# Local attention layers: softmax rows scaled on GpSimd and turned by the identity, and the last FFN tile's two halves in one matmul tile

### Which function is being tuned?

```python
def _layer(x, wqkv, qs, ksc, wo, lg, lb, w1, b1, w2, b2):
    h = shift_token(x)
    q, k, v = jnp.split(h @ wqkv, 3, axis=-1)
    ...
    sim = jnp.einsum('bhwid,bhwjd->bhwij', bq, bk)     # a window of 128 rows sees itself and the window before
    sim = jnp.where(mask, -jnp.finfo(sim.dtype).max, sim)
    attn = jax.nn.softmax(sim, axis=-1)
    out = jnp.einsum('bhwij,bhwjd->bhwid', attn, bv)
    ...
    x = x + o @ wo
    h = layernorm(shift_token(x)) * lg + lb
    a, g = jnp.split(h @ w1 + b1, 2, axis=-1)          # w1 is 256 x (2 * 682)
    h = a * jax.nn.gelu(g, approximate=False)
    x = x + h @ w2 + b2
    return x
```

### Which lines change?

In the local layers GpSimd no longer builds diagonals: it multiplies each unit's exponents (2 x 256, or 2 x 128 columns) in place by their inverse denominators, and TensorE turns them with a transpose by the identity. VectorE now computes the inverses of pair s-1 ahead of the maxima of pair s. The last tile of the first FFN product (42 columns of each half) is laid out as one weight tile of 128 columns, the second half beginning at column 64, so that one group of matmuls makes both; ScalarE reads the gate from partitions 64 to 105 of the same bank. Its weights and bias come with four more DMAs per layer.

```diff
-        w_1 = sb("c_w_1", [P, DC, 2 * HID])
+        FULL, TAIL = (JC - 1) * P, HID - (JC - 1) * P
+        w_1 = sb("c_w_1", [P, DC, 2 * FULL + P])
...
-                                 (w_1[:, :, :], io["L1_ffn_w1"][l].rearrange("(c p) n -> p c n", p=P)),
+                                 (w_1[:, :, 0:FULL], rows_1(l, 0, FULL)),
+                                 (w_1[:, :, FULL:2 * FULL], rows_1(l, HID, HID + FULL)),
+                                 (w_1[:, :, 2 * FULL:2 * FULL + TAIL], rows_1(l, FULL, HID)),
+                                 (w_1[:, :, 2 * FULL + 64:2 * FULL + 64 + TAIL], rows_1(l, HID + FULL, 2 * HID)),
+                                 (b1_tail[64:64 + TAIL, :, :], io["b1_cols"][l][0:TAIL]),
...
-            def diagonal(it, u):
-
+            def scale_rows(it, u):
+
+                w = P * nk(u)
+                rows = pr[:, u % 6, 0:2 * w].rearrange("p (h n) -> p h n", h=2)
                 pool.wait_ge(inv_ready.s, inv_ready.at(it, u // 2 + 1))
-                if u >= DIAGS:
-                    pool.wait_ge(p_turned.s, p_turned.at(it, u - DIAGS + 1))
-                else:
-                    pool.wait_ge(p_turned.s, p_turned.at(it, 0))
-                pool.tensor_tensor(diag[:, u % DIAGS, :, :], bc(W["ident"][:, :].unsqueeze(1), [P, 2, P]),
-                                   bc(inv[:, u, :].unsqueeze(2), [P, 2, P]), ALU.mult).then_inc(diag_ready.s, 1)
+                pool.tensor_tensor(rows, rows, bc(inv[:, u, :].unsqueeze(2), [P, 2, w]), ALU.mult)\
+                    .then_inc(pr_ready.s, 1)
...
                 inverses(it, 0)
                 for s in range(AHEAD, PAIRS + TURN_LAG):
+                    if s <= PAIRS:
+                        inverses(it, s - 1)
                     if s < PAIRS:
                         maxima(it, s)
-                    if s <= PAIRS:
-                        inverses(it, s - 1)
                     take_p(it, s - TURN_LAG)
...
+                    if j < JC - 1:
+                        act.activation(gl[:, j % 2, :], ps_s[:, pair(j) + 1, :], ACT.Gelu, bias=b1_cols[:, 1, j:j + 1])\
+                            .then_inc(gl_ready.s, 1)
+                    else:
+                        act.activation(gl[0:m, j % 2, :], ps_s[64:64 + m, pair(j), :], ACT.Gelu, bias=b1_tail[64:64 + m, 1, JC - 1:JC])\
+                            .then_inc(gl_ready.s, 1)
...
                 for u in (2 * s, 2 * s + 1):
-                    pe.wait_ge(diag_ready.s, diag_ready.at(it, u + 1))
+                    pe.wait_ge(pr_ready.s, pr_ready.at(it, u + 1))
                     if u >= 2:
                         pe.wait_ge(pt_ready.s, pt_ready.at(it, u - 1))
                     for k in range(2 * nk(u)):
-                        last = pe.matmul(ps_t[:, u % 2, k * P:(k + 1) * P], pr[:, u % 6, k * P:(k + 1) * P],
-                                         diag[:, u % DIAGS, k // nk(u), :], start=True, stop=True)
+                        last = pe.transpose(ps_t[:, u % 2, k * P:(k + 1) * P], pr[:, u % 6, k * P:(k + 1) * P],
+                                            W["ident"][:, :])
                     last.then_inc(p_turned.s, 1)
...
-                    for a in range(2):
+                    for a in range(2 if j < JC - 1 else 1):
+                        at = a * FULL + j * P if j < JC - 1 else 2 * FULL
                         for k in range(DC):
-                            last = pe.matmul(ps_s[0:m, pair(j) + a, :], w_1[:, k, a * HID + j * P:a * HID + j * P + m],
-                                             hT[:, k, :], start=(k == 0), stop=(k == DC - 1))
+                            last = pe.matmul(ps_s[:, pair(j) + a, :], w_1[:, k, at:at + P], hT[:, k, :],
+                                             start=(k == 0), stop=(k == DC - 1))
```

More of the change, by code:

```diff
@@ L1396, in local_attention_layers @@
     AHEAD, TURN_LAG, PV_LAG = 2, 2, 3
-    DIAGS = 4
     with ExitStack() as ctx:
@@ L1413, in local_attention_layers @@
         b2_row = sb("c_b2_row", [P, D])
+        b1_tail = sb("c_b1_tail", [P, 2, JC])
         qk_scale = sb("c_qk_scale", [P, 2, HD])
@@ L1443, in local_attention_layers @@
         inv = sb("c_inv", [P, UNITS, 2])
-        diag = sb("c_diag", [P, DIAGS, 2, P])
         tiny = sb("c_tiny", [P, 2, NH])
@@ L1469, in local_attention_layers @@
         s_t = ctx.enter_context(nc.semaphore("c_tables"))
-        w_in = S("c_w_in", 16 * 10)
+        w_in = S("c_w_in", 16 * 14)
         rot_ready = S("c_rot_ready", 3)
@@ L1496, in local_attention_layers @@
         inv_ready = S("c_inv_ready", PAIRS)
-        diag_ready = S("c_diag_ready", UNITS)
+        pr_ready = S("c_pr_ready", UNITS)
         oT_ready = S("c_oT_ready", IC)
@@ L1550, in _, with rows_1 @@
                 sp.dma_start(dst, src).then_inc(s_t, 16)
+            def rows_1(l, a, b):
+                return io["L1_ffn_w1"][l][:, a:b].rearrange("(c p) n -> p c n", p=P)
             def layer(l):
                 sp.wait_ge(xo_ready.s, xo_ready.at(l * NB, 0))
-                sp.wait_ge(s_c, 12)
+                sp.wait_ge(s_c, 13)
                 for dst, src in ((w_qkv[:, :, :], io["L1_ffn_wqkv"][l].rearrange("(c p) n -> p c n", p=P)),
                                  (w_o[:, :, :], io["L1_ffn_wo"][l].rearrange("(c p) n -> p c n", p=P)),
-                                 (w_1[:, :, :], io["L1_ffn_w1"][l].rearrange("(c p) n -> p c n", p=P)),
+                                 (w_1[:, :, 0:FULL], rows_1(l, 0, FULL)),
[3 more added lines that the diff above has]
+                                 (b1_tail[64:64 + TAIL, :, :], io["b1_cols"][l][0:TAIL]),
                                  (w_2[:, 0:JC - 1, :], io["L1_ffn_w2"][l, 0:(JC - 1) * P, :].rearrange("(c p) n -> p c n", p=P)),
@@ L1595, in _ @@
             pool.memset(w_2[:, JC - 1, :], 0.0).then_inc(s_c, 1)
+            pool.memset(w_1[:, :, 2 * FULL:2 * FULL + P], 0.0).then_inc(s_c, 1)
             pool.memset(down[:, :], 0.0).then_inc(s_c, 1)
@@ L1600, in _ @@
             pool.tensor_copy(mask[:, :], mask32[:, :]).then_inc(s_c, 1)
-            pool.wait_ge(s_c, 10)
+            pool.wait_ge(s_c, 11)
             pool.affine_select(out=down[:, :], in_=down[:, :], compare_op=ALU.not_equal, fill=1.0,
@@ L1606, in _ @@
                                base=P - 1, pattern=[[1, P]], channel_multiplier=-1).then_inc(s_c, 1)
-            pool.wait_ge(s_c, 12)
+            pool.wait_ge(s_c, 13)
             def turn_heads(n, t):
@@ L1668, in body @@
                 for u in range(UNITS):
-                    diagonal(it, u)
+                    scale_rows(it, u)
                 if more:
@@ L1691, in _ @@
         def _(dve):
-            dve.wait_ge(s_c, 12)
+            dve.wait_ge(s_c, 13)
             dve.wait_ge(s_t, 48)
@@ L1831, in _ @@
         def _(act):
-            act.wait_ge(s_c, 12)
+            act.wait_ge(s_c, 13)
             def take_x(l, n):
@@ L1917, in body @@
                         act.wait_ge(hid_ready.s, hid_ready.at(it, j - 1))
-                    act.activation(gl[0:m, j % 2, :], ps_s[0:m, pair(j) + 1, :], ACT.Gelu, bias=b1_cols[0:m, 1, j:j + 1])\
-                        .then_inc(gl_ready.s, 1)
+                    if j < JC - 1:
[4 more added lines that the diff above has]
+                            .then_inc(gl_ready.s, 1)
                     if more and j >= JC - TT:
@@ L1932, in _ @@
         def _(pe):
-            pe.wait_ge(s_c, 12)
+            pe.wait_ge(s_c, 13)
             def turn(dst, src, k):
@@ L2091, in body @@
                 for j in range(JC):
-                    m = jj(j)
                     if j >= 2:
```

### What did one profiled run look like?

How to read it: one execution, slowest core, us unless ns; L and a number is a source line. 1 busy time by engine, 2 the same in 40 slices (tenths; PEclk the granted TensorE clock), 3 DMA queues, 4 the chain that set the end, 5 groups by cost and what they waited for, 6 DMA issues and landing times. The chain is left out here.

```text
span 4057.9 us, 50744 instructions
## 1 busy us (share of the span) xinstructions
PE 3422.8 (84%) x16940; PEld 2020.1 (50%) x16940; DVE 2641.3 (65%) x3666; ACT 1653.9 (41%) x4077; POOL 1504.0 (37%) x973
## 2 busy tenths in 40 slices
PE   2668787787877785989999689999999699999998
PEld 1324243343434343556665456666665356666665
DVE  6798898989798985666665455555554355555553
ACT  1554545454544542445554423333333133333332
POOL 1545555554545453000000044444443244444441
PEclk8888888887989888888888789999999899999999
DMA  1220202020202100000000100000000100000000
GB/s 44 94 89 11 89 10 89 10 89 10 89 32 78 56 38 24 19 23 21 16 16 16 62 15 16 16 16 16 16 16 11 65 16 21 21 21 21 21 16 16
DMA packets 76172, 137.74 MB, mean 34 GB/s; under 512 B 6370, under 2 KB 65846, under 8 KB 67910
## 3 DMA queue, kind: packets, MB, share of 16 engines
q1 hardware_dynamic: 67654, 128.46, 8.8%
q10 hardware_dynamic: 8448, 8.39, 0.6%
HBM read 115.34 MB, written 21.50 MB: 34 GB/s over the span
## 5 line engine op out<-in xcount | busy, mean ns | idle before, releaser
L902 PE MATMUL ps_y<-hb,ident 128*128 128x512 f32 x1024 | 593.0, 712 | 223.0 <-DVE hb L602 222.9
L492 POOL TENSOR_TENSOR hb<-bcB,du 128x1024 f32<-128x1024 f32 x256 | 603.1, 2369 | 380.8 <-PE ps_y L902 377.3
L592 DVE TENSOR_TENSOR_SCAN ps_dA<-ps_dA,hb 128x1024 f32<-128x1024 f32 x256 | 585.8, 2288 | 90.8 <-POOL hb L492 56.9
L902 PEld LDWEIGHTS ps_y<-hb,ident 128*128 128x128 f32 x1024 | 212.1, 222 | 506.4 <-DVE hb L602 300.0
L2099 PE MATMUL c_ps_s<-c_hT,c_w 128*128 128x512 f32 (+1 forms) x768 | 349.6, 603 | 17.2 <-DVE c_hid L1815 15.4
L1231 ACT ACTIVATE b_pr<-b_ps_s,b_negmax 128x256 f32<-128x256 f32 (+1 forms) x512 | 263.3, 525 | 244.0 <-DVE b_negmax L1162 243.2
L1637 POOL TENSOR_TENSOR c_diag<-ident,c_inv 128x256 f32<-128x256 f32 x256 | 151.4, 612 | 567.6 <-DVE c_inv L1749 566.0
L1866 ACT ACTIVATE c_pr<-c_ps_s,c_negmax 128x256 f32<-128x256 f32 (+1 forms) x512 | 221.8, 445 | 310.4 <-DVE c_negmax L1744 310.4
L725 ACT ACTIVATE ps_dA<-delta,a_neg 128x511 f32<-128x511 f32 x512 | 329.3, 674 | 0.6
L602 DVE TENSOR_TENSOR hb<-ps_dA,bcC 128x1024 f32<-128x1024 f32 x256 | 312.2, 1219 | 5.2
L1744 DVE TENSOR_REDUCE c_negmax<-c_ps_s 128x2 f32<-128x512 f32 (+1 forms) x256 | 147.8, 619 | 210.4 <-PE c_ps_s L1987 209.7
(11 more groups left out here) (233 smaller groups left out, 6352.3 us busy)
## 6 DMA issues: line engine op xcount, KB each, us to landing
bcB<-bc_scratch SPq DMA_DIRECT2D x32, 1024.0 KB, 4.5
bcC<-bc_scratch SPq DMA_DIRECT2D x32, 1024.0 KB, 6.5
c_x<-stream_scratch SPq DMA_DIRECT2D x16, 512.0 KB, 4.8
c_xr<-stream_scratch SPq DMA_DIRECT2D x16, 512.0 KB, 4.3
xn<-in_x_dram SPq DMA_DIRECT2D x8, 512.0 KB, 6.9
xr<-in_x_dram SPq DMA_DIRECT2D x8, 512.0 KB, 3.8
x_scratch<-xr SPq DMA_DIRECT2D x8, 512.0 KB, 2.9
b_x<-x_scratch SPq DMA_DIRECT2D x8, 512.0 KB, 3.9
```

The lines of the kernel that those rows point to most:

```text
L492: pool.tensor_tensor(hb[:, s % RING, :, :], bcB[:, states(g), :], bc(du[:, c % 2, :].unsqueeze(1), [P, NG, T]), ALU.mult)\
L592: dve.tensor_tensor_scan(flat(h_all), flat(h_all), flat(tile), 0.0, ALU.mult, ALU.add)\
L902: last = pe.matmul(ps_y[:, :], W["ident"][:, :], hb[:, r % RING, i, :], start=False, stop=(g == GROUPS - 1 and i == NG - 1))
```

### How fast was the old version?

| | |
|---|---|
| time, median of 3 | 4060.12 us (4054.41 to 4060.67) |
| profiled execution | 4059.69 us, span 4057.9 us |
| TensorE (PE) busy | 3422.8 us, 84% |
| VectorE (DVE) busy | 2641.3 us, 65% |
| ScalarE (ACT) busy | 1653.9 us, 41% |
| GpSimd (POOL) busy | 1504.0 us, 37% |
| PE busy in 2450 to 2650 us, local layers | 195.76 of 200 us, granted clock 1.00 |
| DVE, ACT, POOL busy there | 102.33, 67.51, 82.44 us |

### Faster or slower?

Faster: a run takes 3.1% less time than it did.

The changed kernel takes 3933.01 us (median; 3931.43 to 3934.79) against 4058.64 us of the kernel before timed beside it: ratio 0.9692, 95% interval 0.9675 to 0.9709, 125.6 us less. The prediction said 3931 us. The profiled execution spans 3933.0 us (4057.9 before).

What follows compares the result with a forecast made beforehand. The prediction took TensorE to set the pace where the change acts: 4060 less 113 us of turning and 28 us of tail, plus 12 us of waits, gave 3931 us, range 3900 to 3985 us.

Steps and rivals of the forecast that it cites:

- TensorE sets the pace in the local layers: Where the change acts: TensorE busy 195.76 of 200 us at full granted clock, other engines little more than half busy.
- A full pair's turning goes from 2.05 to 1.04 us, 113 us in all: Local layers' turning on TensorE: 16 passes become eight transposes per full pair, about 7.1 us per sequence, 113 us over 16.
- The FFN tail halves, 28 us: Last tile of the first FFN product: four products of 512 columns become two, saving 1.78 us per sequence, 28 us in all.
- GpSimd's multiply takes 0.95 to 1.2 us a unit and hides behind a lag of two pairs: GpSimd in local layers: work per full unit grows from 0.61 us, about 2.2 us a pair in a 3.6 us step.
- rival of 2.5 us a unit and 4085 us: In-place multiply on GpSimd sets 5.0 us per pair against 4.6, about 4085 us less the tail; slower was given 0.03.
- The last pair waits for GpSimd's rows, 12 us in all: Each sequence's last pair follows its exponents closely and may wait 0.5 to 1 us, about 12 us over 16 sequences.
- VectorE's inverses ahead of its maxima cost nothing: VectorE's reordering should cost it nothing as long as a pair's exponents end before the next scores.
- lag of two pairs to hide in: GpSimd's about 2.2 us a pair, in a step of 3.6 us instead of 4.6, has two pairs' lag to hide in.

### Why was the prediction right, and where its terms were off?

The prediction said 3931 us, within 3900 to 3985 us; measured were 3933.0 us. (A pass of the loop is one sequence; its attention is eight pairs of units, of which pairs 0 and 4 have half the columns, and a unit is one tile of 128 queries for two heads.) The main cause is that each softmax row tile is turned in one pass of TensorE instead of two, on the engine that sets the pace, and it is shown: with only the transposes replaced by ordinary matmuls with the identity, everything else kept, the kernel took 4029.0 us, 96 us more, and had 1792 matmul passes in the turning again instead of 896. The rest is the FFN tail: alone it took the kernel from 4058.6 to 4025.6 us.

- **TensorE sets the pace in the local layers.** Right. It is busy 99.43 of 101.65 us in a pass before and 90.98 of 93.70 us after, so matmul passes that fall away shorten the loop by what they took, but for small waits. The granted clock was 1.00 in both passes, though half of the turning's passes were gone.

- **A full pair's turning goes from 2.05 to 1.04 us, 113 us in all.** Right in kind, a little large. From start to start it went from 1.98 to 1.02 us, 0.96 us a pair and not 1.01 (the group of transposes that the prediction measured by took 0.97 us from start to start before, 2516.66 to 2517.63 us), and the first pair of a pass is no such case, since its second unit still waits for GpSimd: it went from 1.12 to 0.84 us. Six times 0.96, the other half pair's 0.51 (1.09 to 0.58 us) and 0.28 are 6.55 us a pass, 105 us. The Trainium skill ("TensorE: Matmul & The Clock Gate", Terms) gives a transpose mode four times faster for FP32. The trace shows two times, from one matmul with a diagonal to one transpose of a 128x128 f32 tile: two passes became one of the same length, 283 and 282 ns in flight.

- **The FFN tail halves, 28 us.** Right, perhaps slightly small: 33.0 us with the tail alone, and 30.8 us as its share of the full change (3963.8 - 3933.0), each from medians of runs that differ by 3 to 8 us among themselves. Start to start it saves 3.56 - 1.72 = 1.84 us, 29 us over 16 sequences, and the gelu and the transposes behind it made TensorE wait nowhere new.

- **GpSimd's multiply takes 0.95 to 1.2 us a unit and hides behind a lag of two pairs.** Right: 1.04 us a full unit, 2.04 us a pair in a step of 3.65 us; the lag is that TensorE turns a pair two steps after its scores. Cutting the multiply to two columns a unit gave only 9.7 us, so little of it was not hidden. The rival of 2.5 us a unit and 4085 us did not come about. The Trainium skill ("GPSIMD Engine Reference", Key points) warns that GpSimd shares its SBUF interfaces with VectorE, with contention where VectorE's instruction is in a two-port mode or has two inputs in SBUF. No run here shows that case: the maxima and the copies that VectorE does beside the multiply read one tile each, in PSUM, and the maxima took a mean of 619 ns before, after, and with the multiply cut.

- **The last pair waits for GpSimd's rows, 12 us in all.** This step failed, in place and in size. The last pair waited 0.17 us in two of the 16 passes and not at all in the others, and the waits for GpSimd's rows were 12.1 us where those for the diagonals had been 13.0. New are 7 us, and nearly all of them are at the turning of pair 6, which follows a half-size weighing and finds VectorE's copy of pair 5 unfinished (0.45 us, once a pass).

- **VectorE's inverses ahead of its maxima cost nothing.** True, but this step missed what the move does. With the order of before the changed kernel took 3956.9 us, 24 us more. The inverses of a pair then come 1.7 us later against TensorE, GpSimd's 2.04 us follow them, and the turning waits for the rows (38.1 us of waits for rows and copies instead of 20.0). With GpSimd's multiply cut to two columns both orders take the same, 3923.0 and 3923.3 us. So the multiply costs about 10 us with the inverses first and 34 us with the maxima first: the "lag of two pairs to hide in" was as good as forecast only because of this move. The prediction took the lag as given by TensorE's order and didn't ask when GpSimd could begin.

The terms as measured: 105 of turning plus 31 of the tail, less 7 of waits, are 129 us against 125.6 us timed. The turning's term comes from a single pass and the tail's from timed runs, and the remaining 3 us are not traced. The forecast turning was 8 us too large, the tail 3 us too small and the added waits 5 us too large, and these cancelled: that the total came out within 2 us is partly luck.

### What carries over to other kernels?

Where TensorE bounds a loop, count its recorded passes: here a matmul with a diagonal or an identity that only turned f32 data cost two (1792 in all), a transpose one (896), and a scaling folded into the matmul can be worth moving to an idle engine for that. Then ask when the idle engine can begin and not only how long it takes: here a two-line reordering on VectorE decided a quarter of what the turning part gains (24 of about 95 us). Two narrow weight tiles that share their moving operand can be worth laying into one: the pair of 42 columns took 3.56 us apart and 1.72 us together.

### What did the runs show of the hardware that was not expected?

- A narrow weight tile made the matmul no cheaper: the tail's eight passes of 42 columns took 3.56 us from start to start, and four passes of 128 columns 1.72 us, so 0.45 and 0.43 us a pass of 512 moving columns.
- A wait that the profile puts down to the copies (0.97 us) was GpSimd's: cutting GpSimd's work alone took such waits from 15.5 to 8.3 us. Where an instruction waits for two signals, the named one needs a check against the times of the other.
- GpSimd ran the in-place multiply with a broadcast factor at 1.04 us for 512 columns, next to VectorE reading PSUM and writing SBUF, and VectorE's maxima took a mean of 619 ns with it and with the multiply cut to two columns.
